# Layer norm feeding the first projections: ropes two tiles later, odd tiles on ScalarE, weights behind more tiles of x

## The edit

Ropes in the layer norm loop run two tiles later than before. Odd tiles are normalised by ScalarE (`x*rs + (-mean*rs)`) right behind their Ln and Exp; VectorE gives it -mean. `v_nx` now counts even tiles and `a_nx` odd ones, in whoever waits for a normalised tile. The order of the first units is another table. The pieces of weights 0 to 4 of the loading order wait for the tiles of x in `BEHIND`; before only pieces 0 and 4 waited, for tiles 1 and 11. Pieces are loaded in the order `FIRST = [0, 2, 3, 1, 4, 5]` (k, v, v, q, then k and q of the second head).

```diff
 def start_order():
-    ready = {3: ["k0", "v0", "v1", "q0"], 5: ["v2"], 7: ["k1", "q1", "v3"],
-             9: ["v4"], 11: ["k2", "v5"], 13: ["v6"], 15: ["k3", "v7"]}
-    order, waiting = [], []
+    after = {3: ["k0"], 5: ["v0"], 6: ["v1"], 7: ["v2"], 8: ["k1"], 9: ["v3", "q0"], 10: ["v4"],
+             11: ["k2"], 12: ["v5", "q1"], 13: ["v6"], 15: ["k3", "v7"]}
+    order = []
     for i in range(NLN):
-        order.append(("x", i))
-        waiting += ready.get(i, [])
-        if waiting:
-            order.append(waiting.pop(0))
-    return order + waiting
+        order += [("x", i)] + after.get(i, [])
+    return order
...
+BEHIND = {0: 1, 1: 3, 2: 4, 3: 6, 4: 11}
...
-    ropes = [0] + [sum(1 for u in ROPE_NO if u < units[i - 1]) for i in range(1, NLN)]
+    ropes = [0] * 3 + [sum(1 for u in ROPE_NO if u < units[i - 3]) for i in range(3, NLN)]
...
 # prog_scalar, loop over tiles
             e.activation(rs[i % 2][:], rs[i % 2][:], AF.Exp, scale=-0.5).then_inc(S["a_rs"])
+            if i % 2:
+                e.wait_ge(S["a_rs"], i + 1)
+                e.wait_ge(S["v_mn"], i // 2 + 1)
+                e.activation(bneg[:], mneg[:], AF.Copy, scale=rs[1][:, 0:1]).then_inc(S["a_bn"])
+                e.wait_ge(S["a_bn"], i // 2 + 1)
+                if i >= 2:
+                    e.wait_ge(S["p_xt"], 2 * (i - 2) + 2)
+                e.activation(xb[1][:], x_nat[i % 4][:], AF.Identity, bias=bneg[:],
+                             scale=rs[1][:, 0:1]).then_inc(S["a_nx"])
             if i:
                 u = leave_tile(i - 1, u)
...
 # prog_vector, loop over tiles
             e.bn_aggr(bmv[i % 2][:], bst[i % 2][:]).then_inc(S["v_ba"])
+            if i % 2:
+                e.wait_ge(S["v_ba"], i + 1)
+                if i >= 2:
+                    e.wait_ge(S["a_bn"], i // 2)
+                e.tensor_scalar_mul(mneg[:], bmv[1][:, 0:1], -1.0).then_inc(S["v_mn"])
             if i:
-                normalise(i - 1)
+                if i % 2:
+                    normalise(i - 1)
                 while r < LN_ROPES[i]:
                     rope(r)
                     r += 1
-        normalise(NLN - 1)
...
 # prog_gpsimd
-            if n == 0:
-                e.wait_ge(S["dX1"], 16)
-            elif n == 4:
-                e.wait_ge(S["dX3"], 48)
+            if n in BEHIND:
+                e.wait_ge(S[f"dX{BEHIND[n] % 4}"], 16 * (BEHIND[n] // 4 + 1))
```

More of the change, by code:

```diff
@@ L56 @@
     "dID", "dMK", "dRC", "dRS", "v_const",
-    "dX0", "dX1", "dX2", "dX3", "v_bs", "v_ba", "a_ln", "a_rs", "v_nx", "p_xt", "a_xe",
+    "dX0", "dX1", "dX2", "dX3", "v_bs", "v_ba", "a_ln", "a_rs", "v_mn", "a_bn", "v_nx", "a_nx", "p_xt", "a_xe",
     *[f"dA{i}" for i in range(6)], *[f"dB{i}" for i in range(9)],
@@ L219, in build_nc @@
     rs = [A.alloc(1) for _ in range(2)]
+    mneg = A.alloc(1)
+    bneg = A.alloc(1)
     mx = [A.alloc(1) for _ in range(2)]
@@ L355, in prog_sync @@
             if i >= 4:
-                e.wait_ge(S["v_nx"], i - 3)
+                e.wait_ge(S["a_nx" if i % 2 else "v_nx"], (i - 4) // 2 + 1)
             e.dma_start(out=x_nat[i % 4][:], in_=xN[i * 128:(i + 1) * 128, :]).then_inc(S[f"dX{i % 4}"], 16)
@@ L448, in turn_x @@
         def turn_x(i):
-            e.wait_ge(S["v_nx"], i + 1)
+            e.wait_ge(S["a_nx" if i % 2 else "v_nx"], i // 2 + 1)
             for b in range(2):
@@ L636, in prog_scalar @@
             e.wait_ge(S["v_ba"], i + 1)
-            if i >= 2:
-                e.wait_ge(S["v_nx"], i - 1)
+            if i >= 2 and i % 2 == 0:
+                e.wait_ge(S["v_nx"], i // 2)
+            elif i >= 2:
+                e.wait_ge(S["a_nx"], i // 2)
+                e.wait_ge(S["a_bn"], i // 2)
             e.activation(rs[i % 2][:], bmv[i % 2][:, 1:2], AF.Ln, bias=LN_EPS).then_inc(S["a_ln"])
@@ L754, in prog_vector @@
             if i >= 2:
-                e.wait_ge(S["v_nx"], i - 1)
+                if i % 2 == 0:
+                    e.wait_ge(S["v_nx"], i // 2)
+                else:
+                    e.wait_ge(S["v_mn"], i // 2)
                 e.wait_ge(S["a_ln"], i - 1)
             e.bn_aggr(bmv[i % 2][:], bst[i % 2][:]).then_inc(S["v_ba"])
+            if i % 2:
+                e.wait_ge(S["v_ba"], i + 1)
+                if i >= 2:
+                    e.wait_ge(S["a_bn"], i // 2)
+                e.tensor_scalar_mul(mneg[:], bmv[1][:, 0:1], -1.0).then_inc(S["v_mn"])
             if i:
-                normalise(i - 1)
+                if i % 2:
+                    normalise(i - 1)
                 while r < LN_ROPES[i]:
```

## The computation

```python
def reference(x, w_atten, w_proj, w_gate, w_up, w_down):   # x: (4, 2048, 2048), I = 8192
    xn = (x - mean(x)) / sqrt(var(x) + 1e-5)               # layer norm over the last axis
    q, k, v = split(xn @ w_atten.T)                        # 16 heads of 128
    q, k = rope(q), rope(k)
    att = softmax(causal(q @ k.T / sqrt(128)))
    s = (att @ v) @ w_proj.T
    h = silu(xn @ w_gate) * (xn @ w_up)
    h = keep_2_largest_of_every_4(h)
    g = silu(h @ w_down)
    return x + s * g
```

## The kernel as it stood

| | |
|---|---|
| median of 3 runs | 2355.92 us (lowest 2355.23) |
| profiled execution, own time | 2359.06 us |
| its span, slowest core | 2357.5 us |
| TensorE busy | 2244.5 us (95%) |
| VectorE busy | 1006.0 us (43%) |
| ScalarE busy | 617.6 us (26%) |
| DMA queues | 217.38 MB moved, mean 92 GB/s |

### Its profile

The page is one execution under the profiler, slowest core; times in us unless marked ns, Lnnn a source line. Parts: engine busy times, 40 slices in busy tenths (PEclk is TensorE's granted clock), DMA queues, the critical chain, the costliest instruction groups (busy, mean ns, idle before and its releaser), DMA issues.

```text
span 2357.5 us, 35698 instructions; the slowest of 8 cores (2340.6 to 2357.5 us)
## 1 busy us (share of the span) xinstructions
PE 2244.5 (95%) x12736; PEld 1189.3 (50%) x12736; DVE 1006.0 (43%) x1441; ACT 617.6 (26%) x1066; POOL 137.0 (6%) x260
## 2 busy tenths in 40 slices
PE   2679999999999998999999999999999999999999
PEld 2546675766757654444444444444444444444444
DVE  4637777676776765003333334444333330100011
ACT  2323344343443334212222222222222210000000
POOL 0000000000000000000000000000000000000000
PEclk9799999999999999999999999999999999999999
DMA  7532213222131323663344344444554569766661
GB/s 218 150 51 54 55 28 71 37 56 55 28 71 37 56 48 65 137 149 72 72 82 80 72 73 85 76 99 90 104 102 90 97 143 251 162 130 129 130 136 47
DMA packets 82732, 217.38 MB, mean 92 GB/s; under 512 B 9984, under 2 KB 30592, under 8 KB 80000
## 3 DMA queue, kind: packets, MB, share of 16 engines
q0 software_dynamic: 36864, 134.23, 34.5%
q1 hardware_dynamic: 44576, 79.94, 10.6%
q10 hardware_dynamic: 1120, 0.92, 0.1%
HBM read 311.53 MB, written 25.17 MB: 143 GB/s over the span
## 4 chain that ended last, share of the span: by engine, by line
PE 77%; DVE 8%; DMA 6%; issue 6%; ACT 1%; DVEq 1%; SPq 0%; ACTq 0%
PE ps L553 36%; PE ps L572 19%; PE ps L431 8%; PE ps L538 5%; DMA arena<-arena 5%; PE ps L442 4%; DVE arena L785 3%; DVE arena L715 2%; PE ps L519 1%; DMA arena<-xN 1%; PE ps L466 1%; PE ps L490 1%; DVE arena L713 1%; PE ps L420 1%; DVE arena L751 1%
## 5 line engine op out<-in xcount | busy, mean ns | idle before, releaser
L553 PE MATMUL ps<-arena 128*128 128x512 bf16 x3968 | 856.6, 379 | 0.0
L553 PEld LDWEIGHTS ps<-arena 128*128 128x128 bf16 x3968 | 388.2, 98 | 468.2
L572 PE MATMUL ps<-arena 128*128 128x512 bf16 x2048 | 442.2, 379 | 1.1 <-DVE arena L836 1.1
L442 PE MATMUL ps<-arena 128*128 128x512 bf16 x1536 | 361.4, 383 | 3.1 <-ACT arena L629 3.1
L836 DVE TENSOR_TENSOR arena<-arena,ps 128x512 f32<-128x512 f32 x124 | 85.0, 686 | 634.0 <-PE ps L553 634.0
L572 PEld LDWEIGHTS ps<-arena 128*128 128x128 bf16 x2048 | 200.3, 98 | 242.9 <-issue 1.5
L431 PE MATMUL ps<-arena 128*128 128x256 bf16 x2048 | 247.4, 277 | 0.0
L442 PEld LDWEIGHTS ps<-arena 128*128 128x128 bf16 x1536 | 146.3, 99 | 154.9 <-issue 10.7
L660 ACT ACTIVATE arena<-ps,arena 128x256 f32<-128x256 f32 (+7 forms) x128 | 156.3, 1221 | 238.8 <-DVE arena L789 238.7
L683 ACT ACTIVATE arena<-arena 128x512 f32<-128x512 f32 x128 | 80.6, 629 | 518.6 <-DVE arena L836 518.6
L431 PEld LDWEIGHTS ps<-arena 128*128 128x128 bf16 x2048 | 200.6, 100 | 26.3
(11 more groups left out here) (51 smaller groups left out, 1378.3 us busy)
## 6 DMA issues: line engine op xcount, KB each, us to landing
arena<-wgu POOLq DMA_DIRECT2D x128, 512.0 KB, 6.4
arena<-wd POOLq DMA_DIRECT2D x64, 512.0 KB, 6.7
arena<-wqkv POOLq DMA_DIRECT2D x48, 512.0 KB, 6.2
arena<-xN SPq DMA_DIRECT2D x16, 1024.0 KB, 6.9
arena<-arena SPq DMA_DIRECT2D x178, 64.0 KB, 2.6
arena<-wp POOLq DMA_DIRECT2D x16, 512.0 KB, 6.2
d_s<-arena SPq DMA_DIRECT2D x32, 256.0 KB, 4.1
d_hT<-arena SPq DMA_DIRECT2D x16, 512.0 KB, 7.0
```

Of the source, the lines that this page charges most:

```text
L442: mm = e.matmul(bank[:], w[:, f, :], xnv[tile // 2][:, f, (tile % 2) * 512:(tile % 2 + 1) * 512], start=(f == 0), stop=(f == NF - 1))
L553: mm = e.matmul(ps[2 * p + up][:], w[:, f, :], xnv[0][:, f, half * 512:(half + 1) * 512], start=(f == 0), stop=(f == NF - 1))
L572: mm = e.matmul(ps[2 * (fc % 4) + half][:], w[:, j, :], hT[16 * q + j][:, half * 512:(half + 1) * 512], start=(q == 0 and j == 0), stop=(q ...
```

## Timing with the edit

New time over old: 0.9861, so faster.

The changed kernel takes 2322.11 us (median of 5 runs, 2320.11 to 2324.01), against 2355.92 us for the kernel before. The ratio is 0.9861, with a 95% interval of 0.9844 to 0.9879. The gain is 33.8 us, 1.4%. Slow executions, in which a whole die is granted a lower clock, are left out of the ratios and of the medians of the experiments.

The account below looks back on a forecast made before the run. TensorE was taken as the limit from about 37 us: 18.7 + 45.1 = 64 us of work, plus 3.5 and 12 us, ends the phase near 116 us, some 35 us earlier; less 4 us, 2355.9 - 31 = 2325 us, range 2310 to 2342.

Parts of the forecast that it names:

- this mechanism: Phase before attention: VectorE stands still inside ropes, 29.7 us for the unit's eviction and 29.5 us for swaps; late ropes remove this.
- The end of the stage: Last projection before attention: forecast to end near 116 us instead of 152, some 35 us earlier.
- The start: Layer norm loop: the first v unit can start at about 37 us, and TensorE is the limit from then.
- The transposes: TensorE's work left after about 37 us: ten tiles of transposes at 1.87 us, 18.7 us in the sum.
- The 12 us for waits and the lower clock: Phase before attention: 12 us allowed for waits on evictions and for stretches at the lower clock.
- ScalarE as the way to the other side: Odd tiles: ScalarE's normalising, held behind unfinished units' evictions, adds 5 us waits; eight give about 2358 us; no separate chance.
- 4 us for a last rope: End of the phase: say 4 us of the gain goes to a last rope waiting for its swap among new weights.
- only moved: Everything behind the phase before attention is bound by TensorE and only moves: 2355.9 - 31 = 2325 us.
- x tile 4 some 8 us earlier: Loading of x: with weight pieces 2, 3 and 1 behind x tiles 3, 4 and 6, x4 should land some 8 us earlier.
- Odd tiles on ScalarE: Layer norm loop: tile 3 is normalised without waiting for x4; ScalarE gets about 2.5 us more per pair and has room.

## Review

### Why the prediction was right, and where its parts were not

**The main cause.** 2325 us was predicted, 2310 to 2342 as the range; 2322.11 us was measured. The gain comes from one part of the change, the ropes that run two tiles later: VectorE no longer stands still inside a rope. With this one line alone put into the kernel before, the kernel took 2321.49 us, a ratio of 0.9821 (0.9802 to 0.984) to the kernel before on the same chip; with this line alone taken back out of the changed kernel, it took 2372.31 us, a ratio of 1.003 (1.0006 to 1.0053). The prediction named this mechanism first, and it was right. It named ScalarE's odd tiles and the later weights beside it, and these won nothing that the total shows; and its sum came out near by errors that cancel, as shown below.

**How it works.** VectorE runs in the order of its program. A rope right behind its unit waits for the eviction and then for the swap of halves by DMA, and the statistics and the normalising of the next x tiles stand behind it. Inside the loop over tiles these waits added up to 32.6 us on the slowest core before and to 7.6 us after (5.09 and 2.49; another 0.76 us lies behind the last tile). In the kernel before, one rope looks like this on VectorE:

```profile
88.16 0.69 DVE L713 TENSOR_TENSOR arena<-arena 128x512 f32<-128x512 bf16 x1 [3.78 <-ACT arena L600]
91.71 0.69 DVE L715 TENSOR_TENSOR arena<-arena 128x512 f32<-128x512 bf16 x1 [2.86 <-DMA arena<-arena]
```

and in the changed kernel:

```profile
55.40 0.69 DVE L728 TENSOR_TENSOR arena<-arena 128x512 f32<-128x512 bf16 x1 [5.09 <-DMA arena<-arena]
...
88.15 0.68 DVE L726 TENSOR_TENSOR arena<-arena 128x512 f32<-128x512 bf16 x1
88.75 0.68 DVE L728 TENSOR_TENSOR arena<-arena 128x512 f32<-128x512 bf16 x1
```

The rope at 88 us waits for nothing. The one at 55 us, the first, still waits 5.09 us, since its swap took 10.15 us: two tiles are not late enough for it.

**A stop of TensorE costs twice.** TensorE on the slowest core of the kernel before, around two of its stops (start us, us, what, and in brackets the idle time before it):

```profile
88.00 3.62 PE L442 MATMUL ps<-arena 128*128 128x512 bf16 x16
98.03 1.86 PE L455 MATMUL ps<-arena 128*128 128x128 bf16 x16 [6.41 <-DVE arena L741]
99.69 4.95 PE L431 MATMUL ps<-arena 128*128 128x256 bf16 x32
110.64 1.87 PE L455 MATMUL ps<-arena 128*128 128x128 bf16 x16 [6.00 <-DVE arena L741]
112.30 5.46 PE L431 MATMUL ps<-arena 128*128 128x256 bf16 x32
117.59 1.06 PE L455 MATMUL ps<-arena 128*128 128x128 bf16 x16
```

and the granted clock (the value before the last two) of the kernel before, right behind the stop that ends at 98.03 us:

```profile
98.00:100.00 2.00, 1.97 (x18) 1.94 (x19) 0.37 (x1) 0.87 (x1) 0.00 (x0) 0.50 0.70 168
```

Between 55 and 135 us there were five such stops, 28.5 us in all. After each the clock is at its lower level, 1.2 GHz: the transposes of a tile take 1.86 instead of 1.06 us and the next unit 4.95 to 5.50 instead of 3.66 us, some 2.4 us more, so five stops cost about 40 us. In the changed kernel one such stop is left, 5.8 us and its slow restart, about 8 us; it follows the first rope's 5.09 us. So about 32 us of stops went, where the stage became 30.2 us shorter. The prediction said that VectorE's waits hold up the tiles, but it didn't price the stops: its sum counted the work that is left, with 12 us for all waits and the lower clock, and the slow restarts, about 2.4 us for each stop, have no term of their own.

**The end of the stage.** The prediction had TensorE as the limit from 37 us, when the first v unit can start, and the last projection before attention ended near 116 us. It ended at 121.5 us (151.7 before), and three terms of the sum were off:

- The start. The first v unit started at 45.5 us, 8.5 us late. The first unit of all, k, started at 38.45 us (43.55 before) after a wait of 9.4 us for ScalarE, an effect of order: ScalarE evicts tile 3 only behind the Ln of tile 4, and that has to wait for x tile 4. In the kernel before TensorE had waited 13.56 us for tile 3 itself at this place, and that wait was exchanged for this one.
- The transposes. Ten tiles were priced at 1.87 us each, 18.7 us. That is their time at the lower clock, while the units beside them were priced at the full clock. Nine of the ten ran at the full clock and took 0.89 to 0.91 us in the chain, all ten about 10 us: nearly 9 us too much in the sum.
- The 12 us for waits and the lower clock. From 45.5 us to the end TensorE waited 13.3 us, and two units at the lower clock (4.95 and 5.30 us in the chain) cost 3.3 us more than at 3.47 us each: some 17 us, so the 12 us were 5 us too few.

The terms cancel in part: 8.5 + 5 - 9 leaves some 4 us, most of the 5.5 us by which the stage ended late. That the end came out this near owes something to luck.

**ScalarE as the way to the other side.** The prediction's way to a slower kernel was that ScalarE, held by a unit that TensorE hasn't finished, delays each odd tile by 5 us, 40 us in all. This did not happen: TensorE waited for a tile of ScalarE's once, for 0.4 us, the same on all eight cores. TensorE's waits for ScalarE's evictions rose from 3.1 to 14.2 us, but 9.4 us of that is the wait at the start, which is for x tile 4.

**4 us for a last rope.** The prediction gave 4 us back to a last rope waiting for its swap. From the end of the last projection to the first score it was 4.7 us before and is 4.5 us after: this rope waited as long before the change, and nothing was lost. So a stage forecast 5.5 us too short and 4 us deducted for nothing nearly cancelled: the sum gave 31 us, the stage 30.2 us. The other 3.6 us of the 33.8 us lie behind the stage, which the prediction held to be only moved. The closeness of 2325 to 2322 us owes something to luck at each of these steps.

**x tile 4 some 8 us earlier.** VectorE started on it 3.6 us earlier by the median over the cores (31.9 against 35.5 us). On the slowest core it landed 2.6 us earlier (32.7 against 35.3 us): the transfer took 4.2 us less (14.62 against 18.83 us), but it was issued 1.7 us later. Two rope tables and two of the four pieces of weights still travel with it; the tables land some 20 us after their issue. Whether they hold it back was not tried. With all four pieces of weights loaded together again, as before, VectorE started on tile 4 at 35.2 us and the changed kernel took 2324.57 us (ratio 0.984): this part is worth about 3 us of the stage at the most, and nothing that the total shows.

**Odd tiles on ScalarE.** The prediction counted them as part of the gain, in that tile 3 doesn't wait for the next tile. With late ropes alone the first score came at 123.5 us, with late ropes and ScalarE's odd tiles at 123.0 us (medians of the cores). VectorE had idle time for x either way (22.0 us in the changed kernel, 20.2 us with late ropes alone), so taking 8 x 1.35 us from it buys nothing. The kernel with everything changed but these tiles took 2342.29 us, but in the profiled execution this is the time of two cores at a granted clock of 0.81; its other six had spans of 2312.6 to 2323.5 us, against 2313.8 to 2318.6 us in the changed kernel.

**What stays open.** The total fell by 33.8 us, TensorE's first attention score on the slowest core came 30.4 us earlier (156.4 to 126.0 us). What is left lies in the attention stage: from first score to output projection the slowest core of the kernel before (core 6) took 785.9 us, the slowest core after 777.3 us. The medians over cores are the same, 778.3 and 777.8 us, so it isn't work saved but a slowest core that lags less. The waits of core 6 show 17.2 us of TensorE for VectorE's normalised scores where core 1 of the same execution has 10.0 us; why was not settled. Nor was it settled what brings about the lowered clock of a pair. With all tiles on VectorE and the rest changed all four executions had one, with late ropes alone, where VectorE has all tiles too, none of three, on another chip, on which the kernel before had one in all four of its executions.

### What to carry to other kernels

When an engine that runs in program order serves both the chain that feeds TensorE and a side job with a round trip in it (as here the rope: evict, swap by DMA, come back), put the side job so late that its inputs have long arrived; in this kernel one line that runs the ropes two tiles later was worth as much as that line with a new split of work, a new order of units and a new feed of weights. Before splitting work over engines, look whether the engine is busy or held: VectorE was busy for 11 to 13 of each 20 us from 40 to 120 us in the kernel before, and its waits said where the rest went. And take a bundled change apart, since three of these four parts won nothing measurable.

### What the runs showed of the hardware

A pair of cores can be granted 0.81 of the full TensorE clock while others have 1.00: so it was from 150 to 210 us with all tiles on VectorE and the rest changed, with TensorE busy for the whole 60 us; from 240 us on the pair had 1.00 again, with TensorE busy for 29 of 30 us. A projection unit of 16 matmuls took 4.38 us on core 5 of that kernel, against 3.62 us in the changed kernel. The pairs were 4 and 5, or 0 and 1, in the profiled executions. 0.81 is neither of the two levels of 1.2 and 2.4 GHz. The Trainium skill, "TensorE: Matmul & The Clock Gate", section "Seeing it yourself", describes a third state of 13/16, 81.2%, set by a peak-current limiter, and says that it takes the whole die. The level agrees with the 0.81 of this trace; the extent doesn't in this trace, since cores 6 and 7 of the same die had mean clocks of 0.994 and 0.997 and only cores 4 and 5 had 0.984 and 0.983. The measurement decides: here it took a pair. Both extents occur in this case: in an execution of 2779.19 us of the changed kernel with the ropes back where they were, all four cores of one die had 0.812 to 0.817 over the whole span and the other four 0.984 to 0.988, as the page says.

The swap, two transfers of 64 KB within SBUF, took 2.03 us at 123 us in the kernel before, in a window in which the DMA engines were busy for 0.03 of the time, and 10.15 us from 45 to 55 us in the changed kernel, in a window in which they were busy for 0.96 of the time with x and weights. The Trainium skill, "DMA: Bandwidth & Descriptors", section "Issuing engines are not separate DMA queues", says that transfers of all issuing engines run on the same 16 engines and interleave. By that rule a small transfer from ScalarE's queue shares them with the megabytes of the other queues, and this trace agrees. With the ropes back at one tile behind their unit and the rest of the change kept, three swaps took 9.63, 8.38 and 6.67 us, and VectorE's waits in ropes inside the loop over tiles came to 49.0 us, against 32.6 us in the kernel before; this agrees with its first attention score at 159.3 us against 155.3 us.
